# Attention with a gated mix: the order of values, transposes and projections within a step of the pipeline

## The diff under test

In TensorE's step the values move from the end (group s-1) to just behind the scores (group s-2), the four transposes stand in a row, all side jobs follow in a row, and the output of s-2 ends the step. probsT gets a second buffer. The v projection is cut by groups of four heads (both token blocks side by side in one bank) in place of halves, so that the side jobs are spread anew over the steps. ScalarE copies attnT after the second exponential and empties the side banks after the third and the fourth. The divisions of head 3 move into the step of their scores.

```diff
-JOBS = ((("qk", 2), ("qk", 3), ("v", 0, 0), ("v", 0, 1)),
-        (("qk", 4), ("qk", 5), ("v", 1, 0), ("v", 1, 1)),
-        (("qk", 6), ("qk", 7), ("xT",), ("mix_rk",)),
+JOBS = ((("qk", 2), ("qk", 3), ("v", 0), ("v", 1)),
+        (("qk", 4), ("qk", 5), ("v", 2), ("mix_rk",)),
+        (("qk", 6), ("qk", 7), ("v", 3), ("xT",)),
         (("qk", 0), ("qk", 1), ("mix_v",)))
...
-        probsT = sb("probsT", [P, GROUP, CAUSAL])
+        probsT = sb("probsT", [P, 2, GROUP, CAUSAL])
...
             def step_work(s):          # GpSimd
-                norm_head(s.back(1), 3)
+                if s.t == 2 and s.batch():
+                    wait(pool, relu_done, s.count(1, 1))
+                    pool.tensor_tensor(k_act[:], k_relu[:], k_relu[:], ALU.mult).then_inc(k_act_done, 1)
+                norm_head(s, 1)
...
-                norm_head(s, 1)
+                norm_head(s, 3)
...
                 elif kind == "v":      # TensorE
-                    half, b = what
+                    group = what[0]
...
+                    for b in range(QB):
+                        block_tokens = slice(b * P, (b + 1) * P)
+                        mm = split_product(out[:, b * GROUP_COLS:(b + 1) * GROUP_COLS],
+                                           (xnT_hi[:, block_tokens], xnT_lo[:, block_tokens]),
+                                           [w[:, heads, :] for w in wv])
...
             def pv_work(s):
-                u = s.back(1)
+                u = s.back(2)
...
             def step_work(s):          # TensorE
                 if s.batch():
                     for j in range(PAIRS_PER):
                         score_pair(s, j)
-                side_work(s, 0)
-                side_work(s, 1)
-                turn_head(s, 0)
-                turn_head(s, 1)
-                side_work(s, 2)
-                turn_head(s, 2)
-                turn_head(s, 3)
-                side_work(s, 3)
+                pv_work(s)
+                for k in range(GROUP):
+                    turn_head(s, k)
+                for i in range(len(JOBS[s.t])):
+                    side_work(s, i)
...
                 out_work(s)
-                pv_work(s)
...
             def step_work(s):          # ScalarE
-                u = s.back(2)
-                if u.batch():
-                    wait(act, pv_done, u.groups())
-                    act.copy(attnT[:, u.t % 2, :, :], ps_attn[:]).then_inc(attnT_done, 1)
                 exp_head(s, 0)
-                side_work(s, 0)
                 exp_head(s, 1)
-                side_work(s, 1)
+                attn_out(s)
                 exp_head(s, 2)
                 copy_head(s, 1)
+                side_work(s, 0)
+                side_work(s, 1)
+                exp_head(s, 3)
                 side_work(s, 2)
-                exp_head(s, 3)
                 side_work(s, 3)
...
             def step_work(s):          # VectorE
-                u = s.back(1)
-                top_head(s, 0)
-                invert_head(u, 3)
-                top_head(s, 1)
-                top_head(s, 2)
-                top_head(s, 3)
-                mix_work(s)
+                for k in range(GROUP):
+                    top_head(s, k)
+                early_work(s)
                 invert_head(s, 0)
-                copy_head(s, 0)
                 norm_head(s, 0)
                 invert_head(s, 1)
+                copy_head(s, 0)
                 copy_head(s, 2)
                 copy_head(s, 3)
                 invert_head(s, 2)
-                late_work(s)
                 norm_head(s, 2)
+                mix_work(s)
+                invert_head(s, 3)
```

More of the change, by code:

```diff
@@ L16 @@
 CAUSAL = P + TOKENS
-HALF = HEADS * D // 2
 EPS = 1e-5
@@ L26 @@
 GROUP = HEADS // STEPS
+GROUP_COLS = GROUP * D
 PAIRS_PER = GROUP // 2
 START, LAST = -4, 2 * STEPS - 2
-JOBS = ((("qk", 2), ("qk", 3), ("v", 0, 0), ("v", 0, 1)),
-        (("qk", 4), ("qk", 5), ("v", 1, 0), ("v", 1, 1)),
-        (("qk", 6), ("qk", 7), ("xT",), ("mix_rk",)),
+JOBS = ((("qk", 2), ("qk", 3), ("v", 0), ("v", 1)),
+        (("qk", 4), ("qk", 5), ("v", 2), ("mix_rk",)),
+        (("qk", 6), ("qk", 7), ("v", 3), ("xT",)),
         (("qk", 0), ("qk", 1), ("mix_v",)))
@@ L95, in job @@
         kind, *what = JOBS[self.t][i]
-        per, at = {"qk": (PAIRS, what[0] if what else 0), "v": (4, 2 * what[0] + what[-1] if what else 0)}.get(kind, (1, 0))
+        per, at = {"qk": PAIRS, "v": STEPS}.get(kind, 1), what[0] if what else 0
         return self.count(per, per * self.ahead(i) + at + 1)
     def job_before(self, i):
-        if i >= 2:
+        if i >= 2 and self.has_job(i - 2):
             return self, i - 2
@@ L313, in step_work @@
                                        ALU.mult).then_inc(xn_done, 1)
-                if s.t == 3 and s.batch():
-                    wait(pool, relu_done, s.count(1, 1))
-                    pool.tensor_tensor(k_act[:], k_relu[:], k_relu[:], ALU.mult).then_inc(k_act_done, 1)
                 if s.t == 3 and s.batch(1):
@@ L356, in side_work @@
                 elif kind == "v":
-                    half, b = what
+                    group = what[0]
                     if s.number() is not None and s.number() < STEPS:
-                        pe.wait_ge(weights_split, 3 * chunk_of((half + 1) * PAIRS - 1) + 3)
+                        pe.wait_ge(weights_split, 3 * chunk_of((group + 1) * GROUP - 1) + 3)
                     wait(pe, xnT_split, s.count(1, 1))
[L361 to L364, removed]
+                    heads = slice(group * GROUP, (group + 1) * GROUP)
+                    for b in range(QB):
[3 more added lines that the diff above has]
+                                           [w[:, heads, :] for w in wv])
                 elif kind == "mix_rk":
                     wait(pe, mix_done, s.count(1, 1))
-                    if s.number() == s.t:
+                    if s.number() is not None and s.number() < STEPS:
                         pe.wait_ge(weights_in, 16 * WEIGHT_LOADS)
@@ L395, in turn_head @@
                         wait(pe, masked_done, s.heads(k))
+                    else:
+                        wait(pe, copied(k), s.back(2).copies(k))
                     for n in range(CAUSAL // P):
@@ L419, in pv_work @@
                         wait(pe, copied(k), u.copies(k))
-                    wait(pe, v_ready, u.count(4, 2 if u.t < 2 else 4))
+                    wait(pe, v_ready, u.groups())
                     wait(pe, attnT_done, u.back(1).groups())
@@ L428, in pv_work @@
                                 mm = pe.matmul(ps_attn[at, queries], v[:, b, h * D:(h + 1) * D],
-                                               probsT[:, 2 * j + n, cols], start=(b == 0), stop=(b == QB - 1))
+                                               probsT[:, u.t % 2, 2 * j + n, cols], start=(b == 0), stop=(b == QB - 1))
                     mm.then_inc(pv_done, 1)
@@ L480, in side_work @@
                 elif kind == "v":
-                    half, b = what
-                    act.copy(v[:, b, half * HALF:(half + 1) * HALF], out[:]).then_inc(v_ready, 1)
+                    group = what[0]
+                    wait(act, pv_done, s.count(STEPS, group + 1 - STEPS))
+                    act.copy(v[:, :, group * GROUP_COLS:(group + 1) * GROUP_COLS],
+                             out[:].rearrange("p (b c) -> p b c", b=QB)).then_inc(v_ready, 1)
                 elif kind == "xT":
@@ L504, in exp_head, with attn_out @@
                     last.then_inc(exp_done, 1)
+            def attn_out(s):
+                u = s.back(2)
+                if u.batch():
+                    wait(act, pv_done, u.groups())
+                    act.copy(attnT[:, u.t % 2, :, :], ps_attn[:]).then_inc(attnT_done, 1)
             def copy_head(s, k):
@@ L509, in copy_head @@
                     wait(act, turned, u.heads(k))
-                    wait(act, pv_done, u.back(1).groups())
-                    act.copy(probsT[:, k, :], ps_head[k][:, 0:CAUSAL]).then_inc(probsT_act, 1)
+                    wait(act, pv_done, u.back(2).groups())
+                    act.copy(probsT[:, u.t % 2, k, :], ps_head[k][:, 0:CAUSAL]).then_inc(probsT_act, 1)
             def step_work(s):
-                u = s.back(2)
-                if u.batch():
-                    wait(act, pv_done, u.groups())
-                    act.copy(attnT[:, u.t % 2, :, :], ps_attn[:]).then_inc(attnT_done, 1)
                 exp_head(s, 0)
-                side_work(s, 0)
                 exp_head(s, 1)
-                side_work(s, 1)
+                attn_out(s)
                 exp_head(s, 2)
                 copy_head(s, 1)
+                side_work(s, 0)
+                side_work(s, 1)
+                exp_head(s, 3)
                 side_work(s, 2)
-                exp_head(s, 3)
                 side_work(s, 3)
@@ L576, in copy_head @@
                     wait(dve, turned, u.heads(k))
-                    wait(dve, pv_done, u.back(1).groups())
```

(25 more changed lines are left out.)

## What the kernel has to compute

```python
def _L0_attn_ref(x, qkv_w, qkv_b, out_w, out_b):
    qkv = jnp.einsum('bse,ehd->bshd', x, qkv_w) + qkv_b
    q, k, v = jnp.split(qkv, 3, axis=-1)
    logits = jnp.einsum('bqhd,bkhd->bhqk', q, k) / jnp.sqrt(D)
    logits = jnp.where(tril_mask, logits, large_negative)
    probs = softmax(logits, axis=-1)
    attn = jnp.einsum('bhqk,bkhd->bqhd', probs, v)
    return jnp.einsum('bqhd,hde->bqe', attn, out_w) + out_b

def _L0_ffn_ref(x, W_r, W_k, W_v, mu_r, mu_k):
    x_prev = jnp.concatenate([zeros, x[:, :-1, :]], axis=1)
    xr = mu_r * x + (1.0 - mu_r) * x_prev
    xk = mu_k * x + (1.0 - mu_k) * x_prev
    r = sigmoid(xr @ W_r.T)
    k_act = square(relu(xk @ W_k.T))
    return r * (k_act @ W_v.T)

xn = _layernorm(x)
x = x + _L0_attn_ref(xn, ...) + _L0_ffn_ref(xn, ...)
```

## Baseline

| what | us |
|---|---|
| median of 3 runs | 550.72 |
| the profiled execution's own time | 549.37 |
| its span in the profile | 547.5 |
| TensorE matmul busy (share of span) | 520.2 (95%) |
| ScalarE busy | 438.7 (80%) |
| VectorE busy | 381.7 (70%) |
| GpSimd busy | 178.5 (33%) |
| step 0, 1, 2, 3 of a batch from 276.85 us on (start of scores to start of scores) | 8.47, 8.30, 8.39, 7.75 |
| scores, two qk projections (TensorE, start to start, step 0) | 1.51, 1.52 |
| transposes of two heads, one v projection, output, values | 0.63, 0.80, 0.96, 1.45 |

### One profiled run, no edit

The page is one execution under the profiler, slowest core; times in us unless marked ns, Lnnn a source line. Parts: engine busy times, 40 slices in busy tenths (PEclk is TensorE's granted clock), DMA queues, the critical chain, the costliest instruction groups (busy, mean ns, idle before and its releaser), DMA issues.

```text
span 547.5 us, 15739 instructions
## 1 busy us (share of the span) xinstructions
PE 520.2 (95%) x4176; PEld 428.5 (78%) x4176; DVE 381.7 (70%) x2170; ACT 438.7 (80%) x1546; POOL 178.5 (33%) x365
## 2 busy tenths in 40 slices
PE   3899999999999999999999999999999999999997
PEld 2687888878887877878878877878878878877875
DVE  2857767767767767767667767768768667767755
ACT  4878879879788788879879788788879879789774
POOL 3223333323243233334224233233334324233222
PEclk9999999999999999999999999999999999999999
DMA  6000000100000000000000000000000001000000
GB/s 197 2 10 3 10 21 0 29 0 29 0 0 29 0 29 0 1 28 0 29 0 29 0 0 29 0 29 0 0 29 0 29 0 29 0 0 19 2 21 11
DMA packets 11455, 8.78 MB, mean 16 GB/s; under 512 B 1456, under 2 KB 11056, under 8 KB 11440
## 3 DMA queue, kind: packets, MB, share of 16 engines
q1 hardware_dynamic: 10864, 8.59, 5.3%
q10 hardware_dynamic: 576, 0.01, 0.1%
HBM read 6.50 MB, written 2.10 MB: 16 GB/s over the span
## 4 chain that ended last, share of the span: by engine, by line
PE 87%; ACT 5%; issue 5%; DVE 1%; DMA 1%; POOL 0%; SPq 0%; ACTq 0%
PE ps_side L333 27%; PE ps_head L386 17%; PE ps_attn L428 16%; PE ps_head L398 12%; PE ps_out L410 10%; ACT probs L501 2%; ACT qk L478 2%; PE ps_side L369 2%; PE ps_side L373 1%; PE ps_side L370 1%; DMA wqkv<-qkv_w 1%; PE ps_out L448 0%; DVE probs L569 0%; POOL probs L295 0%; DVE scores L552 0%
## 5 line engine op out<-in xcount | busy, mean ns | idle before, releaser
L501 ACT ACTIVATE probs<-scores,neg_top 128x128 f32<-128x128 f32 (+1 forms) x512 | 229.6, 455 | 65.0 <-DVE neg_top L552 64.9
L295 POOL TENSOR_TENSOR probs<-probs,inv_total 128x128 f32<-128x128 f32 (+1 forms) x256 | 125.5, 511 | 329.8 <-DVE inv_total L562 329.8
L552 DVE CUSTOM_DVE_ANT_0 scores<-ps_head,mask 128x128 f32<-128x128 f32 (+1 forms) x512 | 152.9, 352 | 97.1 <-issue 97.1
L478 ACT ACTIVATE qk<-ps_side,bias 128x256 f32<-128x256 f32 x256 | 105.3, 463 | 3.4 <-PE ps_side L333 3.4
L398 PE MATMUL ps_head<-ident,probs 128*128 128x128 f32 x768 | 104.6, 273 | 0.3 <-DVE neg_top L552 0.2
L428 PE MATMUL ps_attn<-probsT,v 128*64 128x256 f32 (+1 forms) x1024 | 97.3, 332 | 7.5 <-issue 7.5
L386 PE MATMUL ps_head<-qk 64*128 64x256 f32 (+1 forms) x1024 | 102.4, 340 | 0.0
L578 DVE COPY probsT<-ps_head 128x384 f32<-128x384 f32 x192 | 99.0, 543 | 4.1 <-PE ps_head L398 3.7
L428 PEld LDWEIGHTS ps_attn<-probsT,v 128*64 128x64 f32 x1024 | 65.6, 136 | 45.8 <-DVE probsT L578 18.7
L501 ACT ACTIVATION_READ_ACCUMULATOR probs<-scores,neg_top 128x1 f32 x512 | 101.0, 197 | 0.0
L386 PEld LDWEIGHTS ps_head<-qk 64*128 64x128 f32 x1024 | 84.1, 189 | 17.2 <-issue 11.2
(11 more groups left out here) (65 smaller groups left out, 646.7 us busy)
## 6 DMA issues: line engine op xcount, KB each, us to landing
x_in<-x SPq DMA_DIRECT2D x16, 128.0 KB, 2.2
x_res<-xT SPq DMA_DIRECT2D x16, 128.0 KB, 2.3
outT<-y SPq DMA_DIRECT2D x16, 128.0 KB, 1.8
wqkv<-qkv_w SPq DMA_DIRECT2D x2, 384.0 KB, 4.7
wqkv<-qkv_w SPq DMA_DIRECT2D x1, 768.0 KB, 6.9
wo<-out_w SPq DMA_DIRECT2D x1, 512.0 KB, 7.3
mix_wr<-w_r SPq DMA_DIRECT2D x1, 64.0 KB, 6.5
mix_wk<-w_k SPq DMA_DIRECT2D x1, 64.0 KB, 6.3
```

What stands on the lines that cost most here:

```text
L295: last = pool.tensor_tensor(block_probs, block_probs, inv_total[:, k, b:b + 1].to_broadcast([P, width]), ALU.mult)
L478: last = act.activation(qk[:, p, cols], out[:, cols], ACT.Identity, bias=bias[:, n, p:p + 1])
L501: last = act.activation(probs[:, s.t % 2, k, cols], scores[:, k, cols], ACT.Exp, bias=neg_top[:, k, b:b + 1], scale=-1.0, accum_out=total[ ...
L552: last = dve.tensor_tensor_reduce(scores[:, k, cols], ps_head[k][:, cols], mask[:, cols], -D ** -0.5, HIGHEST, ALU.add, ALU.min, neg_top[: ...
```

## Timing with the edit

The kernel now needs 1.1% more time.

The changed kernel takes 557.55 us (median of 4 runs, 555.43 to 558.41) against 550.55 us: a ratio of 1.011, 95% interval 1.0068 to 1.0152. It is 7 us slower, by 1.1%. The profiled execution took 555.43 us, with a span of 553.6 us.

A forecast was written before the change was run, and what follows sets the result against it. TensorE was taken to bound the kernel; its four steps, with a wait of about 0.5 us each for bank 0, sum to 33.45 us a batch against 32.9, about +0.5 x 16 = +8 us: 558 us, range 541 to 572.

The forecast's parts named there:

- The chances: For the whole kernel's time against the kernel before: faster 0.22, same 0.12, slower 0.66.
- bank 0 free at 6.15 us: ScalarE empties ps_side bank 0 by 1.8 + 3 x 0.89 + 0.5 + 0.36 + 0.81 = 6.15 us; TensorE waits about 0.5.
- 8.7, 8.95, 8.2 and 7.6 us: TensorE's four steps, reckoned from bank 0 at 6.2 with a restart of 0.1; sum 33.45 us a batch against 32.9.
- Bank 1 was said to hold the fourth job as well: The other ps_side bank, free 0.72 us after bank 0, also makes TensorE's fourth side job wait.
- ScalarE's order: ScalarE empties bank 0 only after exp 0, exp 1, attnT copy, exp 2 and head-1 copy; TensorE waits about 0.5 us a step.
- way to the other side: If ScalarE's chain runs some 0.5 us earlier in a step, the wait vanishes: 30.8 us a batch, 517 us; half gives about 537.
- 30.8 us a batch: Sum of TensorE's four steps without new waits, instead of 32.9 us.
- the restarts of the projections after each pair of transposes: On TensorE, the change removes these restarts and the wait before the values; without new waits, 30.8 us instead of 32.9.
- the divisions are off the path: VectorE and GpSimd work has room: all divisions within the step, masks ready at 3.5 us before the last transpose at 3.9.

## Afterwards

### Why the prediction was right

The forecast was 558 us, slower by 8, and 557.55 was measured against 550.55. The mechanism held in outline: the change took TensorE's old waits away, 1.32 us in each of the 16 batches, and put a new one of 1.68 us a batch ahead of the third side job of the steps. But the forecast named only one of the two causes of the new wait, and two of its terms were off in opposite directions. The difference is also small, 1.1%. The chances (slower 0.66, same 0.12) fit its sign; if times within 2% count as the same, they do not, and the forecast's own 558 us lies within 2%, too.

**The main cause.** All projections of a step now stand in a row on the two PSUM banks of the side jobs. The third needs the bank that the first filled. ScalarE's eviction of that bank (0.81 us) and the two hand-overs last longer than the 0.70 us of the second projection, so TensorE stands still for 0.51, 0.39, 0.39 and 0.39 us in the four steps, 1.68 us a batch or 27 us in 16 batches. With the output of 0.95 us put into this place, and y written early so that the output itself need not wait, the same work took 523.77 us instead of 557.55 (the fastest variant), and no wait of TensorE was left from 100 to 500 us. That is 34 us: a batch took 2.19 us less, the 1.68 of the gaps and 0.51 more, which go with the new neighbours of the output (last section). With half of each q and k eviction left out from the second batch on, the kernel took 535.73 us, 22 us less; gaps of 0.22 us a batch stayed, and (1.68 - 0.22) x 15 = 21.9.

The Trainium skill says in Perfetto Trace Analysis, Matmuls, that independent groups of matmuls should rotate through PSUM banks, so that one group's evacuation overlaps the next group's matmuls. The trace agrees with that only as far as it goes: the banks do rotate here, and a gap of 0.39 us stays, since one projection is shorter than one evacuation with its hand-overs.

**What was taken away.** The old order had gaps too. TensorE in the kernel before, steps 2 and 3, and ScalarE's copy of head 1 in step 3:

```profile
297.52 0.82 PE L398 MATMUL ps_head<-ident,probs 128*128 128x128 f32 x6
298.64 0.70 PE L369 MATMUL ps_side<-x_mix,mix_wr 128*128 128x256 f32 x2 [0.30 <-ACT qk L478]
299.61 1.03 PE L410 MATMUL ps_out<-attnT,wo 128*128 128x256 f32 x4
300.56 1.52 PE L428 MATMUL ps_attn<-probsT,v 128*64 128x256 f32 x16
...
306.79 1.03 PE L410 MATMUL ps_out<-attnT,wo 128*128 128x256 f32 x4
308.31 1.52 PE L428 MATMUL ps_attn<-probsT,v 128*64 128x256 f32 x16 [0.50 <-issue]
```

```profile
307.74 0.47 ACT L511 COPY probsT<-ps_head 128x384 f32<-128x384 f32 x1
```

Two transposes take 0.63 us elsewhere and 1.12 here, so 0.49 is a wait for a side bank. An output takes 0.95 (299.61 to 300.56) and in step 3 1.52, so 0.57 is a wait for the copies of probsT of the same step; the last of them ends at 308.21. With 0.17 and 0.09 ahead of the fourth job in steps 0 and 1 that is 1.32 us a batch. All of it went; 1.68 came. The difference of 0.36 is close to the measured 33.32 - 32.91 = 0.41 us. That the old waits cost time was shown by itself: with nothing but the output moved ahead of the fourth side job, where the kernel before waits for a side bank, it took 535.16 us, 15 less.

**Point by point.** The forecast had bank 0 free at 6.15 us after the scores and TensorE there at 5.7, starting again at 6.2. In step 0 the first exponential came at 1.90, ScalarE reached the bank at 5.39 (5.33 had been reckoned), and TensorE, ready 0.12 us after its last matmul, at 5.76, started at 6.27; in the other steps it started at 6.13. The steps were forecast as 8.7, 8.95, 8.2 and 7.6 us, and were 8.76, 8.78, 8.16 and 7.62. Bank 1 was said to hold the fourth job as well; it did not, that job starts 0.12 us after the matmul before it (286.51 to 286.63).

**Right for half of the reason.** The forecast gave the wait to ScalarE's order: three exponentials, the attnT copy and the copy of head 1 before it empties the bank. That is one of two ways of nearly the same length. The other way is the turn of the bank itself. It needs no queue on ScalarE: fill, hand over, 0.81 us of eviction, hand back, in all 1.21 us from the start of the last matmul into the bank to the start of the next one. The changed kernel shows both. In step 0 ScalarE's queue ends last. In step 2 the fill does: the copy of head 1 lets the next instruction start 0.36 us after itself, as in step 0 (284.57 to 284.93), so at 302.22, but the eviction begins at 302.31, when the first projection has ended. ScalarE, then the last matmul of that projection:

```profile
301.86 0.46 ACT L520 COPY probsT<-ps_head 128x384 f32<-128x384 f32 x1
302.31 1.57 ACT L479 ACTIVATE qk<-ps_side,bias 128x256 f32<-128x256 f32 x4
```

```profile
302.00 0.28 PE L334 MATMUL ps_side<-xnT_hi,wk_lo 128*128 128x256 f32 x1
```

With the copy of head 1 moved behind the evictions, 0.36 us in each step, the kernel still took 555.65 us. Only the surplus of step 0 went (0.38 us instead of 0.51); the waits of 0.38 to 0.39 in the other steps stayed, and there ScalarE idled 0.29 to 0.36 us until TensorE had filled the bank. So about 1.5 of the 1.68 us a batch stay even when ScalarE comes early. The forecast's way to the other side, ScalarE 0.5 us earlier and the wait gone, was wrong for this reason. The turn alone does not set the wait either: with the q and k projections put between the transposes, so that the bank has time to turn, ScalarE's order still held the third job and the kernel took 566.1 us; with both edits no wait for these evictions was left, but the kernel took 552.24 us, since another had come up (up to 1.0 us for y, in step 2). Making ScalarE's way longer counts at once: with the fourth exponential put ahead of the evictions the kernel took 606.71 us, 49 more.

**The terms that were off.** Without waits the steps were said to sum to 30.8 us a batch, since with the waits the restarts of the projections after each pair of transposes would go. But the kernel before without its gaps is 32.91 - 1.32 = 31.59 us and the changed kernel without its own 33.32 - 1.68 = 31.64: the restarts gave nothing. The work was reckoned too short by 0.8 us, and the waits that the forecast steps imply, 33.45 - 30.8 = 2.65, too long by 1.0. That these errors cancel is luck, and the total is better than its parts. For the same reason the way to the other side, 517 us, was too low: the variant in which TensorE waits for nothing took 523.77.

**What did not matter.** The kernel before with its v projections cut by groups took 550.47 us, so the shorter matmuls cost nothing. The changed kernel with the division of head 3 back in the next step took 556.13 us, inside the spread of the changed kernel, so the divisions are off the path, as forecast.

**What stays open.** The value of the new place of the values was not measured alone. The kernel before gains 15 us from moving its output alone (535.16 us), and the fastest variant has 11 us more. Their batches differ by 0.82 us (31.95 against 31.13). By the trace 0.57 of it is the wait for the copies of probsT in step 3, which stays in the one and is gone in the other; what brings the rest was not separated.

### What to carry to other kernels

When jobs that share two buffers are put in a row, compare one buffer's turn (fill end, hand-over, eviction, hand-back) with the length of the job that covers it; where the turn is longer, put work that needs neither buffer between the second and the third job. A chain of waits that names an engine can be one of two ways of equal length: shorten that way by a fixed amount, and if the time stays, look for what now idles. A wait that is filled lets the next one come up (here y, which held the output buffer), so look at the waits again after each step.

### What the runs showed of the hardware

The output of four matmuls with 256 columns takes 0.95 us up to the start of the values or the scores, whose tiles use half of the array's columns or rows (`128*64`, `64*128`), but about 0.68 us up to the start of a v projection. TensorE in the fastest variant:

```profile
278.55 1.02 PE L415 MATMUL ps_out<-attnT,wo 128*128 128x256 f32 x4
279.23 0.47 PE L334 MATMUL ps_side<-wv_hi,xnT_hi 128*128 128x256 f32 x1
...
279.77 0.28 PE L334 MATMUL ps_side<-wv_hi,xnT_hi 128*128 128x256 f32 x1
```

Part of it returns. The first three v matmuls then need 0.54 us up to the fourth, where they need 0.47 in the changed kernel behind its wait (285.81 to 286.28); and from the last v matmul to the scores it is 0.20 us (303.74 to 303.94), where the next piece otherwise starts after 0.12. Net, the fastest variant gains 0.10 to 0.16 us a step in this way, 0.51 a batch, beside the gaps.

In these traces the matmuls of 256 columns of a projection to q, k or v start 0.12 us apart, and two of them last as long as one of 512 (0.23 us, 280.84 to 281.07 in the kernel before). So the v projection could be cut in two at no cost (550.47 against 550.31 us).
